# Vision tower with a routed expert layer on one core: GpSimd's descriptor scratch set to 4 KB a partition

### What is the reference?

```python
h = tok_ref(x, W, b, token, pos)              # patches @ W.T + b, class token, positions
h = h + s5_forward(layernorm(h), ...)         # complex diagonal scan along the 197 tokens
h = h + ffn_ref(layernorm(h), w_gating, gamma, w1, w2)

# ffn_ref
probs = softmax(x @ w_gating); idx1 = argmax(probs)      # six experts, one for each token
gate1 = top1 / (top1 + top2 + 1e-9)
expert_in = tokens sorted to their expert                # capacity is never exceeded here
hidden = gelu(layernorm(expert_in) * gamma @ w1[e])      # 128 -> 512
out = gate1 * (hidden @ w2[e])                           # 512 -> 128, back to the token's place
```

### Which lines change?

[...] No instruction of the kernel's text is changed.

```diff
-    nc = bacc.Bacc("TRN2", target_bir_lowering=False, num_devices=1)
+    nc = bacc.Bacc("TRN2", target_bir_lowering=False, num_devices=1, dynamic_dma_scratch_size=4096)
```

### Where does the old version spend its time?

The page is one execution under the profiler, slowest core; times in us unless marked ns, Lnnn a source line. Parts: engine busy times, 40 slices in busy tenths (PEclk is TensorE's granted clock), DMA queues, the critical chain, the costliest instruction groups (busy, mean ns, idle before and its releaser), DMA issues.

```text
span 849.3 us, 21475 instructions
## 1 busy us (share of the span) xinstructions
PE 813.3 (96%) x6076; PEld 756.1 (89%) x6076; DVE 676.7 (80%) x2995; ACT 465.5 (55%) x1044; POOL 635.6 (75%) x762
## 2 busy tenths in 40 slices
PE   6999999999999999999999789999999999999991
PEld 6999999999999999999999667888888888888891
DVE  5687888888788788878888868887888888788871
ACT  2344344334443443344335267878877887888781
POOL 0267877878877878887788778878777777777764
PEclk8999999999999999999999889999999999999996
DMA  7436445444445444444540554668787887878660
GB/s 240 158 131 197 174 147 168 186 159 165 160 177 174 144 177 162 171 146 177 187 143 26 162 119 156 224 231 301 264 284 268 281 286 248 294 257 298 228 242 9
DMA packets 69120, 163.94 MB, mean 193 GB/s; under 512 B 10380, under 2 KB 44680, under 8 KB 55745
## 3 DMA queue, kind: packets, MB, share of 16 engines
q1 hardware_dynamic: 55398, 136.67, 47.2%
q0 software_dynamic: 12960, 26.26, 9.4%
q10 hardware_dynamic: 704, 0.40, 0.2%
HBM read 77.48 MB, written 28.84 MB: 125 GB/s over the span
## 4 chain that ended last, share of the span: by engine, by line
PE 86%; DVE 4%; POOL 4%; issue 3%; DMA 1%; ACT 1%; SPq 0%; POOLq 0%; DVEq 0%; ACTq 0%
PE ps_h L517 20%; PE ps_oo L539 6%; PE ps_bu L600 5%; PE ps_oo L542 5%; PE ps_oo L541 5%; PE ps_h L518 5%; PE ps_oo L653 4%; PE ps_oo L650 4%; PE ps_oo L651 4%; PE ps_ut L575 3%; PE ps_bu L605 3%; PE ps_rank L682 2%; PE ps_h L673 2%; PE ps_bu L653 2%; PE ps_bu L651 2%
## 5 line engine op out<-in xcount | busy, mean ns | idle before, releaser
L1522 POOL DMA_INDIRECT out<-xm,place_i x208 | 242.2, 1165 | 68.5 <-issue 52.2
L1357 POOL DMA_INDIRECT lists<-rows,dest x197 | 199.1, 1011 | 57.3 <-issue 47.3
L789 ACT ACTIVATE u_b<-h_b,nmr,rs 128x128 f32<-128x128 f32 x197 | 81.3, 483 | 253.2 <-DVE nmr L1182 253.2
L517 PE MATMUL ps_h<-wm,xm 128*128 128x128 f32 x1568 | 208.5, 276 | 5.2 <-DMA wt<-pos 5.2
L517 PEld LDWEIGHTS ps_h<-wm,xm 128*128 128x128 f32 x1568 | 192.5, 193 | 5.4 <-issue 5.4
L1315 DVE TENSOR_TENSOR hidden<-xm,hidden 128x512 fp32r<-128x512 f32 x156 | 103.4, 690 | 59.5 <-ACT xm L863 59.5
L1341 POOL TENSOR_TENSOR rows<-ve,half_t 128x8 f32<-128x8 f32 (+1 forms) x50 | 82.1, 1642 | 4.2
L518 PE MATMUL ps_h<-wt,xt 81*128 81x128 f32 x392 | 76.0, 275 | 0.0
L653 PE MATMUL ps_oo<-hidden,w_t 128*128 128x512 f32 x176 | 70.2, 399 | 1.0 <-DVE hidden L1315 0.9
L650 PE MATMUL ps_oo<-hidden,w_t 128*128 128x512 f32 x176 | 70.0, 398 | 0.0
L651 PE MATMUL ps_oo<-hidden,w_t 128*128 128x512 f32 x176 | 69.4, 394 | 0.0
(11 more groups left out here) (283 smaller groups left out, 2187.7 us busy)
## 6 DMA issues: line engine op xcount, KB each, us to landing
w_t<-w_all SPq DMA_DIRECT2D x55, 1024.0 KB, 5.0
xm<-x_main SPq DMA_DIRECT2D x49, 1024.0 KB
xm<-lists SPq DMA_DIRECT2D x44, 264.0 KB, 5.8
xt<-x_tail SPq DMA_DIRECT2D x49, 152.0 KB
out<-xm,place_i POOLq DMA_INDIRECT x208
lists<-rows,dest POOLq DMA_INDIRECT x197, 3.5
raw<-w SPq DMA_DIRECT2D x12, 256.0 KB, 6.1
xm<-lists SPq DMA_DIRECT2D x16, 132.0 KB
```

The source lines that it names most:

```text
L517: pe.matmul(ps_h[:, rows_t], xm[:, XSLOT[q], c, rows_t], wm[:, c, :], start=(c == 0), stop=False)
L789: last = act.activation(u_b[:, t, :], h_b[:, XSLOT[slot(q, 1)], t, :], ACT.Identity, bias=nmr1[:, t:t + 1], scale=rs1[:, t:t + 1])
L1357: pool.indirect_dma_start(out=lists, out_offset=bass.IndirectOffsetOnAxis(ap=dest[:, qs, t:t + 1], axis=0), in_=rows[:, qs, t, R_H:R_H + L ...
L1522: pool.indirect_dma_start(out=out, out_offset=bass.IndirectOffsetOnAxis(ap=place_i[:, v, j:j + 1], axis=0), in_=res[:, v, j, :], in_offset ...
```

### How long did it take before?

| what | value |
|---|---|
| median of 3 runs | 850.11 us |
| the profiled execution's own time | 851.14 us |
| its span | 849.3 us |
| TensorE busy | 813.3 us (96%) |
| GpSimd busy | 635.6 us (75%) |
| VectorE busy | 676.7 us (80%) |
| software queue's packets, bytes | 12960, 26.26 MB |
| chain that ended last, TensorE's share | 86% |

### What did the forecast say?

The prediction took TensorE to bound the kernel for most of its time; with room left in the scratch no issue gets longer, so 850.1 + 0 us. It forecast 850.2 us, no measurable change, range 848.6 to 853.2.

### Did it help?

New time over old: 0.9905, so faster.

The median of 5 runs is 843.85 us (841.17 to 844.72), against 850.11 us before (849.73 to 850.88, also in 5 runs). The ratio is 0.9905, 95% interval 0.9886 to 0.9924. The profiled execution took 844.43 us with a span of 842.6 us, 6.7 us less than the span of 849.3 us before.

What follows compares the result with a forecast made beforehand.

Steps and rivals of the forecast that it cites:

- TensorE bounds the kernel away from its ends: Middle of first half and the second: TensorE busy 200.00 of 200 us and 149.88 of 150, at granted clock 1.00.
- no issue would get longer for want of room: GpSimd's list writes (1.01 us each, three outstanding, five at worst) and stores (held to twelve) were to keep their length.
- the change can only cost something if the smaller scratch fills: Whole kernel: no instruction moves and it is bound elsewhere for most of its time, so only a full scratch could cost.
- the sum of 850.1 + 0 us: Whole kernel: with room left in the scratch, the change adds 0 to 850.1 us.
- 4 KB leave room for twelve stores: Second half's stores: the code holds them to twelve, waiting for the tile two back after each four; room was expected.
- The chance of 0.06 for a faster kernel: Whole kernel: chance of being faster by over 0.2%, beside 0.78 for within 0.2% and 0.16 for slower.
- The rival that was priced: Store stage: GpSimd waits for or reuses descriptors, stores 0.1 us longer (20.8 us over 208), end 854.6 us; slower chance 0.16.
- GpSimd's 16.3 us of slack: Store stage: of GpSimd's 68.5 us idle, 52.2 us is issue and only 16.3 us real waiting, overrun by 4.5 us.

### Why was the prediction wrong?

It forecast 850.2 us and no change; the kernel took 843.85 us.

**The main cause.** GpSimd's queue ends with a drain, and with the default scratch this drain went on for 7.9 us after the last store had landed; with 4 KB it went on for 0.8 us. The other engines' last rows came right behind it, at 849.3 and 842.6 us, the end of the span. From the end of GpSimd's last store to the end of the drain (the tail) it was 9.2 us before and 2.2 us after, 7.0 us less, of which 0.3 us is given back because the last store ended that much later; the span fell by 6.7 us. With 4 KB of scratch and an unused tensor of 12 KB a partition ahead of all others the kernel took 844.41 us with a tail of 2.2 us, which speaks for the scratch and against the tensors' addresses, though no trace shows an address. With 12 KB the tail was 6.0 us, with 8 KB 2.3 us, with 2 KB 1.7 us.

With the default scratch what the drain cost also went with the number of transfers since the last drain, up to 405. Counted from the last packet of GpSimd's stores to the end of the drain, it was 8.4 us in the kernel before (405 transfers) and with 28 or 56 more transfers at the start. In a run with the scratch left at its default and five drains added among the stores, it was 7.0 us at the first of them (269 transfers), 1.4 us at each of the other four (24 transfers since the drain before) and 2.5 us at the last drain of all (40). A drain of one fixed length, 13.6 us from where the queue takes it up, would have ended those four 2.2 to 2.5 us after the last packet, and the last one 4.0 us after it. These figures fit the theory on record for this run, finished transfers that pile up with a larger scratch and that a drain goes through. It stays the author's theory: no row shows what a drain does inside, or what the scratch holds.

**What held.** The prediction said that TensorE bounds the kernel away from its ends: it is busy for 200.00 of 200 us and 150.00 of 150 us in the two stretches after. It said that no issue would get longer for want of room, and no run shows a wait for room: the list writes took 1008 ns after 1011 ns and landed in a median of 3.5 us as before, and with 2 KB the stores took 1190 ns, no longer than the 1197 ns with 4 KB.

**The step that failed.** It was the sentence that the change can only cost something if the smaller scratch fills, and the sum of 850.1 + 0 us that rested on it. That 4 KB leave room for twelve stores was the author's estimate: no run shows what a store takes of the scratch. What the runs showed in place of the 0 is a tail of 2.2 us where it had been 9.2 us. The scratch was looked at as room that may run short, never as something whose size can itself cost time, so the drain at the end, the one price here that grew with the scratch, had no term. The chance of 0.06 for a faster kernel came with no mechanism either. The trace before had the place in plain sight. The chain of work that ended last stopped with a store that ended at 839.86 us, and the span was 849.3 us: 9.4 us at the end in which no engine worked, and the landing of a list write, 6.0 us at worst, was too short to fill them. The prediction never asked what the program waited for there. The drain's row of 13,601 ns, beside 626 to 1157 ns on ScalarE, TensorE and VectorE, answers it.

**The rival that was priced.** The way to be slower was stores 0.1 us longer, which would overrun GpSimd's 16.3 us of slack. They did get longer, 1197 ns after 1165 ns, 6.8 us over 208 stores, while GpSimd's idle time before them fell by 5.2 us and the last store ended 0.3 us later. Whether the scratch does that is open: with the default scratch and 28 or 56 more transfers at the start the stores took 1181 and 1185 ns, and with 12 KB 1179 ns. The point about the slack itself was right: with five drains put between the stores, each of which left GpSimd idle for 3.3 to 8.9 us, the kernel took 862.91 us.

**What stays open.** From 8 KB down little is left of the price (1.6, 1.4 and 0.9 us after the last packet with 8, 4 and 2 KB), and whether some of the drain's work is then hidden behind the landing can't be read from these traces. How the price grows with the transfers is known at a few counts only, and those from 405 on were 28 apart; so a price that rises and falls with the count, in steps that divide 28, is not ruled out.

### What carries over to other kernels?

Compare the end of the span with the end of the last instruction that does work: here the gap was 9.4 us where no landing of a list write took over 6.0 us, and the rows of the queues at the program's last line said whose it was. Where GpSimd issues many transfers, as the 405 here, try a smaller scratch: 8, 4 and 2 KB each took some 7 us off the tail (9.2 us down to 2.3, 2.2 and 1.7), and no issue of this kernel's, with at most twelve stores in flight by its code, showed a wait for room. Five drains among the stores brought the last tail down to 3.4 us too, but each left GpSimd idle for 3.3 to 8.9 us, and the kernel took 862.91 us.

### What did the runs show of the hardware?

In these runs GpSimd's last drain was not over when its transfers were. With the default scratch it took 13.6 us, 7.9 us of it after the last landing, and after 433 and 461 transfers it went on for the same 7.9 us as after 405. With the same scratch and only 24 transfers since the drain before, four drains in a loop ended 1.4 us after the last packet, where the kernel before had 8.4 us. The tail was 9.2 us with the default, 6.0 us with 12 KB and 2.3 us with 8 KB, which is 0.9 us a KB between 12 and 8 KB ((6.0 - 2.3) / 4), and 2.2 and 1.7 us with 4 and 2 KB.

Drains of the other engines were short. In the trace of before the drains at the start took 7 to 10 ns on VectorE, ScalarE, TensorE's queue of weight loads and SyncE, and 172 ns on GpSimd, which was filling constants just then (four memsets of 98 to 101 ns). At line 88 they took 7 ns on SyncE, 626 ns on ScalarE, 700 ns on TensorE's queue of weight loads, 1157 ns on VectorE and 13,601 ns on GpSimd.
